# An eight-core audio tower: second attention with 32-bit operands in place of fp16 halves, loads on two queues, divisions on VectorE, and new orders on every engine

### What is the reference?

```python
# x: (128, 90, 750); 46 patches of 16 samples for each clip, 192 features
h = patches(x) @ W_tok.T + b_tok                     # K = 1440
h = h + causal_attention(layernorm(h))               # Wq, Wk, Wv: 192 x 192, one head
y = layernorm(h)
# "ffn": a QKV projection with LoRA experts (8 of rank 16, the top 2 by a softmax router)
qkv = y @ W_qkv.T + b_qkv + sum_over_top2(weight * (y @ A.T) @ B_lora.T) * 2
q, k, v = split(qkv)                                 # 12 heads of 16
attn = softmax(q @ k.T / 4)                          # 46 x 46 for each clip and head
h = h + (attn @ v) @ W_proj.T + b_proj
```

### What was edited?

- q, k, v and p2T of the second attention are kept as one 32-bit float each. ScalarE's copy stays, VectorE's 28 subtractions for their low halves go, and each product is one matmul in place of three.
- POOL_PAIRS goes from 6 to 0: VectorE divides all pairs' outputs from PSUM; ScalarE's copies and GpSimd's divisions go.
- The loads are spread over two queues, SyncE's and ScalarE's, with the late weight pack (1.29 MB) last on ScalarE's.
- RING and the orders of calls of all engines are new; the value bias product `vb` stands before the first transposes of the first attention, and GpSimd adds the bias of the output (`h2b_`) between its other steps.

```diff
--- before.py
+++ after.py
@@ -66,7 +66,7 @@
 PAIRS_OF_HEADS = HEADS // 2
 
 
-POOL_PAIRS = 6
+POOL_PAIRS = 0
 
 WS = 256.0
 QS = 16.0
...
@@ -182,15 +182,15 @@
         ad = sb("ad", [P, NTILE, NR])
         adT = sb("adT", [NR, 2, TOK], F16)
 
-        qs = sb("qs", [P, NUNIT, 2, HT], F16)
-        ks = sb("ks", [P, NUNIT, 2, 2, HT], F16)
-        v2_room = sb("v2", [P, CLIPS * 2 * HEADS * (HD + 1)], F16)
-        v2 = v2_room[:].rearrange("p (a o c j e) -> p a o c j e", a=2, o=2, c=CLIPS, j=PAIRS_OF_HEADS)
+        qs = sb("qs", [P, NUNIT, HT])
+        ks = sb("ks", [P, NUNIT, 2, HT])
+        v2_room = sb("v2", [P, CLIPS * HEADS * (HD + 1)])
+        v2 = v2_room[:].rearrange("p (o c j e) -> p o c j e", o=2, c=CLIPS, j=PAIRS_OF_HEADS)
 
         mx = sb("mx", [P, NPAIR, HEADS])
         df = sb("df", [P, 2, HEADS, NT])
         p2 = sb("p2", [P, 2, HEADS, SLOT])
-        p2T = sb("p2T", [P, 2, 2, PAIRS_OF_HEADS, P], F16)
+        p2T = sb("p2T", [P, 2, PAIRS_OF_HEADS, P])
         rc = sb("rc", [P, NPAIR, HEADS])
         o2 = sb("o2", [P, NPAIR, D])
         pvs = sb("pvs", [P, 2, D])
...
+
+        def load_w(eng, q):
+            eng.dma_start(w_raw[0:KR, KP * q:KP * (q + 1), :], w_tok_in[:, KP * q:KP * (q + 1), :]).then_inc(s_w[q], 16)
+
+        def load_xp(eng, t, q):
+            if q == 0:
+                eng.wait_ge(s_onerow, 1)
+            eng.dma_start(raw[0:KR, x_part(t, q)], x[:, x_part(t, q)]).then_inc(s_xp[PARTS * t + q], 16)
+
+        def load_bt(eng):
+            eng.dma_start(w_raw[KR:KR + 1, 0, :], b_tok_in).then_inc(s_bt, 16)
+
+        def load_wqk(eng):
+            eng.dma_start(wqk[:], wqk_in).then_inc(s_wqk, 16)
+
+        def load_wv(eng):
+            eng.dma_start(wv[:], wv_in).then_inc(s_wv, 16)
+
+        def load_late(eng):
+            eng.dma_start(late[:], late_in).then_inc(s_late, 16)
+
+        def load_bq(eng):
+            eng.dma_start(b_qk[:], b_qk_in).then_inc(s_bql, 16)
+
+        def load_x(eng, t):
+            t0, n = TILES[t]
+            eng.wait_ge(s_onerow, 3)
+            eng.dma_start(raw[0:KR, KC * t0:KC * (t0 + n)], x[:, KC * t0:KC * (t0 + n)]).then_inc(s_x[t - PARTED], 16)
+
         block = ctx.enter_context(nc.Block())
 
         @block.sync
         def _(sp):
-            def load_w(q):
...
-            load_bt()
-            load_w(0)
-            load_xp(0, 0)
-            load_xp(1, 0)
-            load_w(1)
-            load_xp(0, 1)
-            load_xp(1, 1)
-            load_w(2)
-            load_xp(0, 2)
-            load_xp(1, 2)
-            load_wqk()
-            load_wv()
-            load_bq()
-            load_x(2)
-            load_x(3)
-            load_late()
-            load_x(4)
-            load_x(5)
+            load_bt(sp)
+            load_w(sp, 0)
+            load_w(sp, 1)
+            load_xp(sp, 1, 1)
+            load_xp(sp, 0, 2)
+            load_wqk(sp)
+            load_x(sp, 3)
+            load_x(sp, 4)
+            load_x(sp, 5)
             store(0)
...
@@ -567,27 +555,21 @@
             rstd1(0)
             rstd1(1)
             rstd1(2)
+            h2b_(0)
             rstd2(0)
+            h2b_(1)
+            rstd2(1)
             rstd1(3)
-            rstd2(1)
             rstd1(4)
+            h2b_(2)
             rstd2(2)
             rstd1(5)
+            h2b_(3)
             rstd2(3)
+            h2b_(4)
             rstd2(4)
-            h2b_(0)
-            h2b_(1)
-            h2b_(2)
-            h2b_(3)
-            h2b_(4)
             h2b_(5)
             rstd2(5)
-            onp(0)
-            onp(1)
-            onp(2)
-            onp(3)
-            onp(4)
-            onp(5)
 
         @block.scalar
         def _(act):
...
@@ -669,23 +651,23 @@
                 act.wait_ge(p_at, u + 1)
                 copy(adT[:, 0, a:b], bank("at", u)[:, 0:b - a], 1 / WS).then_inc(s_adh, 1)
 
-            def qh(u):
+            def qc(u):
                 act.wait_ge(p_q, u + 1)
-                copy(qs[:, u, 0, :], bank("q", u)[:, 0:HT]).then_inc(s_qh, 1)
-
-            def kh(u):
+                copy(qs[:, u, :], bank("q", u)[:, 0:HT]).then_inc(s_q, 1)
+
+            def kc(u):
                 act.wait_ge(p_k, u + 1)
                 if u == 0:
                     act.wait_ge(s_kmask, 1)
                 for odd in range(2):
-                    nc.scalar.activation(ks[:, u, 0, odd, :], bank("k", u)[:, 0:HT], ACT.Identity, scale=k_mask[:, odd:odd + 1]).then_inc(s_kh, 1)
-
-            def cvh(u):
+                    nc.scalar.activation(ks[:, u, odd, :], bank("k", u)[:, 0:HT], ACT.Identity, scale=k_mask[:, odd:odd + 1]).then_inc(s_k, 1)
+
+            def cvc(u):
                 act.wait_ge(p_cv, u + 1)
                 if u == 0:
                     act.wait_ge(s_v2z, 1)
                 for odd in range(2):
-                    copy(v2_place(u, odd, 0), v2_bank(u, odd), VS / WS).then_inc(s_cvh, 1)
+                    copy(v2_place(u, odd), v2_bank(u, odd), VS / WS).then_inc(s_v2, 1)
 
             def ex2(p):
                 act.wait_ge(s_df, p + 1)
@@ -693,13 +675,13 @@
                     act.wait_ge(p_p, p - 1)
                 nc.scalar.activation(p2[0:ROWS, p % 2, :, 0:NT], df[0:ROWS, p % 2], ACT.Exp, scale=HSCALE / (QS * QS)).then_inc(s_p2, 1)
 
-            def p2h(p):
+            def p2c(p):
                 act.wait_ge(p_p, p + 1)
                 if p == 0:
                     act.wait_ge(s_p2z, 2)
                 if p > 1:
                     act.wait_ge(p_pv, p - 1)
-                copy(p2T_used(p, 0), ps_p_used(p)).then_inc(s_p2h, 1)
+                copy(p2T_used(p), ps_p_used(p)).then_inc(s_p2T, 1)
 
             def onc(p):
                 act.wait_ge(p_pv, p + 1)
...
+            load_xp(act, 0, 0)
+            load_xp(act, 1, 0)
+            load_xp(act, 0, 1)
+            load_w(act, 2)
+            load_xp(act, 1, 2)
+            load_wv(act)
+            load_bq(act)
+            load_x(act, 2)
+            load_late(act)
             hc(0)
...
             xnh(0)
             xnh(1)
-            gh(0)
             vc(0)
             vc(1)
+            gh(0)
             hc(2)
+            lateh("ga")
+            lateh("qk")
             ex1(0)
-            lateh("ga")
+            lateh("lora")
             ex1(1)
-            lateh("qk")
+            lateh("v2")
+            lateh("pr")
             xnh(2)
             ptc(0)
             ptc(1)
-            lateh("lora")
-            lateh("v2")
-            lateh("pr")
             vc(2)
             gh(1)
             ln2(0)
...
@@ -987,20 +972,6 @@
                 dve.wait_ge(s_adh, u + 1)
                 low(adT[:, 1, a:b], bank("at", u)[:, 0:b - a], adT[:, 0, a:b], 1 / WS, s_adl)
 
-            def ql(u):
-                dve.wait_ge(s_qh, u + 1)
-                nc.vector.tensor_tensor(qs[:, u, 1, :], bank("q", u)[:, 0:HT], qs[:, u, 0, :], ALU.subtract).then_inc(s_ql, 1)
-
-            def kl(u):
-                dve.wait_ge(s_kh, 2 * u + 2)
-                for odd in range(2):
-                    low(ks[:, u, 1, odd, :], bank("k", u)[:, 0:HT], ks[:, u, 0, odd, :], k_mask[:, odd:odd + 1], s_kl)
-
-            def cvl(u):
-                dve.wait_ge(s_cvh, 2 * u + 2)
-                for odd in range(2):
-                    low(v2_place(u, odd, 1), v2_bank(u, odd), v2_place(u, odd, 0), VS / WS, s_cvl)
-
             def mx2(p):
                 dve.wait_ge(p_s, p + 1)
                 nc.vector.tensor_reduce(mx[0:ROWS, p].rearrange("p (a h) -> p a h", a=2), scores2(p), AX_X, ALU.max).then_inc(s_mx, 1)
@@ -1013,10 +984,6 @@
                                         mx[0:ROWS, p].rearrange("p (a h) -> p a h", a=2).unsqueeze(3).to_broadcast([ROWS, 2, 6, NT]),
                                         ALU.subtract).then_inc(s_df, 1)
 
-            def p2l(p):
-                dve.wait_ge(s_p2h, p + 1)
-                nc.vector.tensor_tensor(p2T_used(p, 1), ps_p_used(p), p2T_used(p, 0), ALU.subtract).then_inc(s_p2l, 1)
-
             def rc_(p):
                 if p < POOL_PAIRS:
                     dve.wait_ge(s_pvs, p + 1)
...
@@ -1056,121 +1023,101 @@
             xnl(1)
             gl(0)
             ms1(2)
+            ln1(2)
             mx1(0)
+            latel("ga")
             mx1(1)
-            ln1(2)
-            latel("ga")
             latel("qk")
+            latel("lora")
+            vb_()
+            latel("v2")
             xnl(2)
-            latel("lora")
+            latel("pr")
             h2_(0)
-            latel("v2")
             ms2(0)
             gl(1)
-            latel("pr")
             h2_(1)
+            ms2(1)
+            mx1(2)
             ms1(3)
-            ms2(1)
...
@@ -1406,17 +1353,16 @@
             def s_(p):
 
                 u, half = p // 2, p % 2
-                pe.wait_ge(s_ql, u + 1)
-                pe.wait_ge(s_kl, 2 * u + 2)
+                pe.wait_ge(s_q, u + 1)
+                pe.wait_ge(s_k, 2 * u + 2)
                 bank_free(pe, "s", p)
```

(387 more changed lines are left out.)

### Where does the old version spend its time?

One profiled execution on the slowest core, in us unless ns is written; L12 is line 12 of the kernel. 1 busy time (PEld: TensorE's weight loads), 2 busy tenths in 40 slices (PEclk: granted clock), 3 DMA queues, 4 the chain that ended last, 5 costly groups with the idle time before them and its releaser, 6 DMA issues.

```text
span 106.4 us, 4090 instructions; the slowest of 8 cores (103.6 to 106.4 us)
## 1 busy us (share of the span) xinstructions
PE 94.1 (88%) x1727; PEld 84.3 (79%) x1727; DVE 71.3 (67%) x201; ACT 46.3 (44%) x121; POOL 27.6 (26%) x82
## 2 busy tenths in 40 slices
PE   3965979589999999999999999999969889599990
PEld 3954967389999999999888778898858679499880
DVE  4920005950379974674776999999898599588981
ACT  4000002500479234543457735777395258357430
POOL 6999305000020345000153490060101001001300
PEclk9999999967999999999999999999999999957999
DMA  0899999998993000000000000000000001000104
GB/s 1 247 221 256 268 209 215 231 217 334 223 217 101 6 0 3 0 0 0 0 6 9 0 6 0 6 0 6 6 0 6 6 0 46 0 6 6 37 25 120
DMA packets 3019, 8.09 MB, mean 76 GB/s; under 512 B 346, under 2 KB 1217, under 8 KB 2873
## 3 DMA queue, kind: packets, MB, share of 16 engines
q1 hardware_dynamic: 3001, 7.83, 29.0%
HBM read 7.27 MB, written 0.57 MB: 74 GB/s over the span
## 4 chain that ended last, share of the span: by engine, by line
PE 68%; DMA 14%; DVE 7%; SPq 5%; issue 4%
PE ps L1220 17%; DMA raw<-x 14%; PE ps L1190 11%; PE ps L1445 5%; PE ps L1430 5%; PE ps L1397 4%; PE ps L1356 4%; PE ps L1366 4%; PE ps L1418 3%; PE ps L1244 2%; SPq L406 2%; PE ps L1306 2%; PE ps L1402 2%; PE ps L1307 2%; PE ps L1246 1%
## 5 line engine op out<-in xcount | busy, mean ns | idle before, releaser
L1220 PE MATMUL ps<-w_raw,raw 120*128 120x192 f32 (+3 forms) x144 | 27.5, 344 | 3.3 <-DMA raw<-x 3.3
L1220 PEld LDWEIGHTS ps<-w_raw,raw 120*128 120x128 f32 (+3 forms) x144 | 24.7, 196 | 4.5 <-issue 2.4
L552 POOL TENSOR_TENSOR o<-pvs,rc 110x192 f32<-110x192 f32 x6 | 3.0, 513 | 24.9 <-DVE rc L1025 24.9
L595 ACT ACTIVATE h<-ps 128x192 f32<-128x192 f32 (+1 forms) x6 | 1.9, 324 | 15.8 <-DVE st L887 15.8
L887 DVE BATCH_NORM_STATS2 st<-ps 128x6 f32<-128x192 f32 (+1 forms) x6 | 2.2, 363 | 9.7 <-PE ps L1220 9.7
L595 ACT ACTIVATE v<-ps 46x384 f16<-46x384 f32 (+2 forms) x14 | 5.9, 418 | 3.0 <-PE ps L1402 2.8
L532 POOL TENSOR_TENSOR ve<-mv,eps 128x1 f32<-128x1 f32 (+1 forms) x12 | 2.4, 196 | 18.5 <-DVE mv L889 18.5
L1356 PE MATMUL ps<-x2T,w_qk 128*64 128x92 f16 x240 | 6.5, 204 | 0.5 <-issue 0.5
L534 POOL TENSOR_TENSOR rs<-ve,minus_half 128x1 f32<-128x1 f32 (+1 forms) x12 | 6.6, 551 | 0.9
L595 ACT ACTIVATE p2T<-ps 128x552 f16<-128x552 f32 x8 | 4.9, 630 | 4.4 <-PE ps L1445 3.0
L1397 PE MATMUL ps<-w_v,x2T 128*46 128x96 f16 x160 | 5.8, 207 | 1.0 <-issue 1.0
(11 more groups left out here) (151 smaller groups left out, 225.2 us busy)
## 6 DMA issues: line engine op xcount, KB each, us to landing
raw<-x SPq DMA_DIRECT2D x3, 720.0 KB, 18.0
raw<-x SPq DMA_DIRECT2D x6, 240.0 KB, 7.7
late<-late_in SPq DMA_DIRECT2D x1, 1293.0 KB, 21.5
w_raw<-w_tok_in SPq DMA_DIRECT2D x3, 360.0 KB, 7.2
raw<-x SPq DMA_DIRECT2D x1, 540.0 KB, 25.0
out<-h2b SPq DMA_DIRECT2D x5, 96.0 KB, 1.7
wqk<-wqk_in SPq DMA_DIRECT2D x1, 384.0 KB, 12.0
wv<-wv_in SPq DMA_DIRECT2D x1, 192.0 KB, 12.4
```

The source lines that it names most:

```text
L595: return nc.scalar.activation(out_, in_, ACT.Copy, scale=scale)
L1220: last = mm(bank("tok", t)[0:n, 0:D], raw[rows, x_chunk(t, j)], w_raw[rows, j, :], start=j == 0, stop=j == KC - 1)
```

### How fast was the old version?

| | |
|---|---|
| time, median of 3 | 109.04 us (108.48 the lowest) |
| profiled execution, its own time | 108.2 us |
| its span | 106.4 us (slowest of 8 cores, 103.6 to 106.4) |
| PE, PEld busy | 94.1, 84.3 us |
| DVE, ACT, POOL busy | 71.3, 46.3, 27.6 us |
| matmuls | 1727 |
| HBM read | 7.27 MB |

### Faster or slower?

Change in run time: +4.2%.

| | before | changed |
|---|---|---|
| time, median | 109.87 us | 113.15 us |
| ratio, with its 95% interval | 1 | 1.042 (1.033 to 1.051) |
| profiled span, slowest core | 106.4 us | 111.5 us |
| PE busy | 94.1 us | 95.9 us |
| DVE busy | 71.3 us | 59.0 us |

What follows compares the result with a forecast made beforehand. From the third token tile's landing at 21.6 us to the end, PE's matmul time and gaps were taken to bound the kernel. Sum: 109.0 - 3.6 (products) - 1.5 (gaps) + 1.5 (loads) = 105.4 us, range 102.0 to 109.0.

Steps and rivals of the forecast that it cites:

- Loads, +1.5 us: Third token tile, on two queues: shares bandwidth with the fourth, starts some 1.5 us later, paid in full by PE.
- The forecast's row of 4.55 us: PE's time in 16 matmuls after 21.6 us, at a lowered clock, read from the profile before the change.
- Price of 32-bit matmuls, factor two, -3.6 us: Scores and attn2: 12 32-bit matmuls at twice the fp16 time replace 36, saving 3.6 us over eight pairs.
- Gaps on PE, -1.5 us: PE's idling near 78 and 91 us, taken as waits for banks VectorE must free: 1.5 us expected back.
- The strongest way to slower, 112.5 us by costly 32-bit matmuls and late loads: Small-tile 32-bit matmuls cost 64 to 80 ns each, 14 us against 10.5; with late loads 112.5 us; slower overall 0.15.
- The terms besides the loads, -5.1 us together: Cheaper products in scores and attn2, 3.6 us, and fewer gaps on PE, 1.5 us, both claimed as savings.

### Why was the prediction wrong?

The forecast was 105.4 us, a gain of 3%. The changed kernel took 113.15 us, a loss of 4.2% (ratio 1.042, interval 1.033 to 1.051).

**The main cause: the spread of the loads over two queues.** With all loads put back on one queue and the rest of the change kept, the kernel took 103.19 us, ratio 0.943 to the kernel before. With only the loads spread and nothing else changed it took 116.95 us, ratio 1.086. The spread costs 8.6% in the old kernel and about 10% in the changed one (1.042 / 0.943 = 1.105), and everything else in the change together is a gain of 5.7%.

How it works: PE (TensorE's matmuls) needs the third token tile at about 22 us, and from there on it is busy nearly to the end, so that every microsecond of delay is paid. In the changed kernel it stood on ScalarE's queue behind seven other loads, most of them with short rows (240 KB in 120 rows, 2 KB each), while SyncE's queue beside it carried long rows of tiles that are wanted later. Between 14 and 20 us the queues moved 211 and 215 packets, but 1.10 and 0.37 MB. On the slowest core the tile landed at 30.7 us in place of 21.6 us. The Trainium skill, in DMA: Bandwidth & Descriptors, section Queues, rings and completion order, says that each DMA engine goes round its queues and switches at packet boundaries; by that rule, the trace agrees, with packet counts within 2% of each other. The Trainium skill, on the same page, section Rules for kernel authors, says that spreading loads over issuing engines does not raise bandwidth; here one queue, the change's two, and two dealt in turn had all moved 4.3 MB between 2 and 20 us.

Two further runs fix the cause. With the loads dealt to both queues in order of need, the fourth and fifth tile beside the third, the third landed at 27.7 us and the kernel took 110.53 us (ratio 1.014). With the fourth and fifth tile moved behind the third, and only early loads left on the second queue, PE started the third tile at 23.2 us without waiting and the kernel took 103.36 us (ratio 0.953, against 0.943 with one queue; the intervals overlap). It is the other queue's later loads that delay an urgent one.

**The clock adds to it.** In the changed kernel PE was nearly idle between 24 and 26 us (0.44 us busy), and from 26 to 36 us its granted clock was 0.50 of full speed, the lower level of 1.2 GHz; the wait for the tile and its matmuls lie inside that stretch. The third tile's first 16 recorded matmuls took 5.49 us, against 2.87 us at 2.4 GHz with one queue. 8.7 us of later start and 2.6 us of slow clock add up to 11.3 us, close to the 11.0 us between the two profiled spans.

Point by point:

- *Loads, +1.5 us: the step that failed.* The forecast let the third tile share bandwidth with the fourth, start some 1.5 us later, and cost PE that much. The direction was right (the third tile late, paid in full), but the 1.5 us had no working, and it left the order within the queues as if it did not matter. It measured 9 us in the old kernel and 10 to 11 us in the changed one. Three things were left out. The share goes by packets, so that the queue of short rows moved a third of the other's bytes. Other loads on ScalarE's queue are late too: PE used the second tile's last part only at 19.3 us in the changed kernel. With the third and fourth tile exchanged, VectorE waited 2.1 us, until 24.1 us, for the 6 KB bias of q and k, the transposes came at 26.0 us and the kernel took 108.48 us. And the clock is at its lower level when the tile comes. The forecast's row of 4.55 us for the tile's 16 matmuls, at a lowered clock, was itself an exception of one core; the seven others took 2.8 to 2.9 us.
- *Price of 32-bit matmuls, factor two, -3.6 us: failed, about +0.6 us in its place.* The price was read from rows of recorded matmuls: eight of 192 columns in 1.33 us, 166 ns each, against 82 ns for fp16. But the program has four matmuls there; a 32-bit matmul is recorded twice. The factor is 332 / 82, about four. The Trainium skill, in FP8 and Floating Point Precision, section TensorE Precision Notes, says that true FP32 makes four passes through the array; by that rule, the trace agrees at 192 columns. On the small tiles the factor is about three, so that three fp16 products and one 32-bit one come out nearly alike: from start to start one pair's scores took 0.48 us in place of 0.49 us, its attn2 (the product with v) 0.76 us in place of 0.67 us, for eight pairs 9.9 us in place of 9.3 us. With the 32-bit operands alone the recorded busy times, in which neighbours overlap, were 13.0 us in place of 12.2 us for attn2 and 10.1 us in place of 8.9 us for the scores.
- *Gaps on PE, -1.5 us: the direction right, the size and the reason not.* With 32-bit operands alone the kernel took 105.44 us (ratio 0.968), about 3 us less than before, though no product became cheaper. PE's idle time between 60 and 96 us fell from 3.3 to 0.6 us on one core, and to 0.6 us on all eight. The forecast put the gaps down to banks that VectorE frees. One of them cannot be that: at 78.4 us the kernel before rests 1.02 us in the middle of the products for v, inside one call that waits for nothing. Whether the fewer instructions or VectorE's lighter work closed the gaps is not settled.
- *The strongest way to slower, 112.5 us by costly 32-bit matmuls and late loads:* the time came near, by luck: the late loads alone made it. The 32-bit matmuls of scores and attn2 took 9.9 us and not 14 us, and the 32-bit operands alone were a gain.
- *The new orders and the divisions on VectorE* had no term in the sum. With one queue, the whole change (103.19 us) against the 32-bit operands alone (105.44 us) leaves a ratio of 0.943 / 0.968 = 0.975 for both together. Part of it shows as less idle time of PE: on the mean of the eight cores 0.2 us in place of 0.4 us between 30 and 40 us, and 0.1 us in place of 0.6 us between 60 and 96 us. They were not tried apart, and what the rest is stays open.
- *The terms besides the loads, -5.1 us together,* came near the 5.7% (about 6 us) that the change gained with all loads on one queue. That was luck: the larger of them, the cheaper products, did not exist, and the gaps and the new orders made up for it.

### What carries over to other kernels?

Here the loads already filled the DMA engines, so a second queue added no bandwidth and removed the order: whatever stood on one queue took its turns against the urgent load on the other. In such a kernel put on the second queue only what is needed before the urgent load, mind small loads at its end (a bias of 6 KB held VectorE up), and compare the queues' packets as well as their bytes. Before a price is taken from recorded matmuls, count them against the calls in the program; a 32-bit one counted twice here.

### What did the runs show of the hardware?

- Two queues took turns by packet: 211 and 215 packets, 1.10 and 0.37 MB in the same 6 us. The forecast had only counted the 3.5 MB of each queue.
- A 32-bit matmul shows as two recorded ones, 96 of the program as 192; at 192 columns it costs 332 ns where fp16 costs 82 ns, and on tiles of 32 rows or 64 columns it still overlaps with its neighbours (48 recorded ones of 92 columns in 1.03 us).
- PE rested 0.74 to 1.02 us in the middle of a run of matmuls that waits for no semaphore, in the kernel before; in the changed kernel PE was busy for all of the 36 us from 60 to 96 us on all eight cores. The cause is open.
- With the fourth and fifth tile on the other queue the third landed at 27.7 us, some 3 us later than I had worked out from the bytes that both queues carry up to it. The turns by packet explain a part: between 14 and 20 us its queue moved 181 packets with 0.51 MB, the other 177 with 0.84 MB. How much of the 3 us that makes is open.
